# Zero products of TensorE in the gaps between the stages of a four-layer transformer: their number and the waits between them

**Trace summary.** How to read it: one execution, slowest core, us unless ns; L and a number is a source line. 1 busy time by engine, 2 the same in 40 slices (tenths; PEclk the granted TensorE clock), 3 DMA queues, 4 the chain that set the end, 5 groups by cost and what they waited for, 6 DMA issues and landing times.

```text
span 481.4 us, 10070 instructions; the slowest of 8 cores (475.4 to 481.4 us)
## 1 busy us (share of the span) xinstructions
PE 371.8 (77%) x3868; PEld 287.1 (60%) x3868; DVE 332.4 (69%) x760; ACT 282.9 (59%) x658; POOL 183.1 (38%) x118
## 2 busy tenths in 40 slices
PE   2688799768696599997859797676769777777866
PEld 1445466645585467775749686565456566664645
DVE  3757977857875457777687467899586359985843
ACT  1536678524827389993464547755282847863834
POOL 1737667312904539781530232560130330701010
PEclk9879989989889899999778899799785999897999
DMA  7944455310330507760210305400120213000000
GB/s 164 270 150 131 133 143 164 100 56 1 95 125 7 180 13 219 223 204 15 57 45 1 121 1 168 152 1 1 25 75 1 99 13 132 1 3 0 3 1 23
DMA packets 13479, 39.90 MB, mean 83 GB/s; under 512 B 1483, under 2 KB 4472, under 8 KB 13432
## 3 DMA queue, kind: packets, MB, share of 16 engines
q1 hardware_dynamic: 13432, 39.25, 27.4%
HBM read 38.99 MB, written 0.26 MB: 82 GB/s over the span
## 4 chain that ended last, share of the span: by engine, by line
PE 40%; DVE 32%; ACT 19%; issue 4%; DMA 2%; POOL 2%; SPq 0%; DVEq 0%; ACTq 0%; POOLq 0%
PE bank L564 11%; PE bank L566 10%; PE bank L565 10%; ACT probs L1024 6%; DVE turned L1100 5%; DVE neg_max L1261 5%; PE bank L816 3%; DVE keys L1148 3%; PE bank L731 2%; ACT turned L1032 2%; DVE mod_raw L1303 2%; DMA vec<-in_vectors 2%; ACT tall L1013 2%; ACT ff_w L928 2%; ACT bank L1013 2%
## 5 line engine op out<-in xcount | busy, mean ns | idle before, releaser
L1024 ACT ACTIVATE probs<-bank,neg_max 128x256 f32<-128x256 f32 (+1 forms) x256 | 85.2, 418 | 48.0 <-DVE neg_max L1261 47.3
L1261 DVE TENSOR_REDUCE neg_max<-bank 128x2 f32<-128x512 f32 (+1 forms) x96 | 58.8, 614 | 25.1 <-PE bank L566 24.1
L1100 DVE TENSOR_TENSOR turned<-bank,turned 128x512 f16<-128x512 f32 (+1 forms) x96 | 64.9, 676 | 14.6 <-ACT turned L1032 13.9
L816 PE MATMUL bank<-ident,probs 128*128 128x128 f32 (+1 forms) x384 | 65.0, 299 | 5.4 <-DVE turned L1100 3.4
L1494 POOL TENSOR_TENSOR rstd<-var_eps,minus_half 128x2 f32<-128x2 f32 (+1 forms) x15 | 9.7, 646 | 147.2 <-DVE var_eps L1117 147.2
L1032 ACT CAST turned<-bank 128x512 f16<-128x512 f32 (+1 forms) x96 | 57.1, 607 | 8.1 <-PE bank L816 8.1
L1472 POOL TENSOR_TENSOR self_w<-staging,self_w 128x1024 f16<-128x1024 f32 x18 | 39.0, 2167 | 47.5 <-ACT self_w L928 47.0
L816 PEld LDWEIGHTS bank<-ident,probs 128*128 128x128 f32 (+1 forms) x384 | 47.8, 158 | 13.3 <-issue 10.5
L1472 POOL TENSOR_TENSOR cross_w<-staging,cross_w 128x1024 f16<-128x1024 f32 (+1 forms) x21 | 43.8, 2085 | 29.3 <-ACT cross_w L928 28.6
L1472 POOL TENSOR_TENSOR ff_w<-staging,ff_w 128x1024 f16<-128x1024 f32 x18 | 38.4, 2132 | 32.4 <-ACT ff_w L928 31.9
L938 ACT ACTIVATE hidden<-bank,shift,gain 128x128 f32<-128x128 f32 x24 | 10.9, 455 | 66.0 <-PE bank L666 65.8
(11 more groups left out here) (196 smaller groups left out, 1248.0 us busy)
## 6 DMA issues: line engine op xcount, KB each, us to landing
staging<-in_w SPq DMA_DIRECT2D x58, 512.0 KB, 4.6
staging<-in_mod_w SPq DMA_DIRECT2D x11, 512.0 KB, 4.3
rows<-in_out_b SPq DMA_DIRECT2D x12, 128.0 KB, 4.5
x<-in_x SPq DMA_DIRECT2D x1, 256.0 KB, 2.9
staging<-in_w SPq DMA_DIRECT2D x1, 256.0 KB, 5.9
out_dram<-x SPq DMA_DIRECT2D x2, 128.0 KB, 1.7
cond<-in_cond SPq DMA_DIRECT2D x1, 128.0 KB, 3.9
cos_t<-in_cos_t SPq DMA_DIRECT2D x1, 128.0 KB, 7.7
```

Source lines behind the costliest of these rows:

```text
L816: last = nc.tensor.transpose(g[0:n, i * N + qt * P:i * N + (qt + 1) * P], probs[:, ring, at:at + n], ident[:])
L1024: last = nc.scalar.activation(probs[:, ring, r * w:(r + 1) * w], bank(st, ("scores", u))[:, r * w:(r + 1) * w], ACT.Exp, bias=neg_max[:, m ...
L1100: return nc.vector.tensor_tensor(o, src, high, ALU.subtract)
L1261: nc.vector.tensor_reduce(neg_max[:, (st.unit0 + u) % 4, 0:rows_n], s, AXX, ALU.max, negate=True)\
```

**Old kernel.**

- time, median of 3 runs: 483.47 us
- profiled execution, its own time: 483.21 us
- its span, slowest core: 481.4 us (475.4 to 481.4 over the cores)
- TensorE matmuls (PE): 371.8 us busy, 77%, 3868 instructions
- VectorE (DVE): 332.4 us, 69%
- ScalarE (ACT): 282.9 us, 59%
- GpSimd (POOL): 183.1 us, 38%
- mean granted clock of TensorE, by core: 0.894 to 0.917 of full speed
- chain that ended last: PE 40%, DVE 32%, ACT 19%, issue 4%, DMA 2%, POOL 2%
- zero products (L654): 62

**Computes.**

```python
def _ln(x, w, b):
    m = jnp.mean(x, axis=-1, keepdims=True)
    v = jnp.var(x, axis=-1, keepdims=True)
    return (x - m) * jax.lax.rsqrt(v + EPS) * w + b
...
mod = jax.nn.silu(time_emb) @ Wmod + bmod
sh1, sc1, sh2, sc2, sh3, sc3 = jnp.split(mod, 6, axis=-1)
h = _ln(x, ln1_w, ln1_b) * (1 + sc1[:, None, :]) + sh1[:, None, :]
qkv = h @ Wqkv + bqkv
q, k, v = jnp.split(qkv, 3, axis=-1)
x = x + _attn(q, k, v) @ Wos + bos
h = _ln(x, ln2_w, ln2_b) * (1 + sc2[:, None, :]) + sh2[:, None, :]
x = x + _attn(h @ Wq + bq, context @ Wk + bk, context @ Wv + bv) @ Woc + boc
h = _ln(x, ln3_w, ln3_b) * (1 + sc3[:, None, :]) + sh3[:, None, :]
x = x + jax.nn.gelu(h @ W1 + b1, approximate=False) @ W2 + b2
```

**Change tried.** The table is replaced: each of the eleven gaps gets the same 16 zero products in five groups. Ahead of the first transposes, 4 are issued at once, 3 after a wait until VectorE has added the residual (of the first token tile after a feed-forward stage, of the second otherwise), and 3 after a wait until the variance of the first tile is made. Behind the transposes of both tiles, 3 are issued at once, and 3 after a wait until ScalarE has taken the second bank of the first tile's transposes. Then the opening projections follow, behind their old waits. The gaps hold 176 zero products in all, in place of 54; the 8 ahead of stage 0 stay.

```diff
-IDLE = {("self", True): (1, 3), ("self", False): (4, 0), ("cross", True): (0, 0), ("cross", False): (5, 0),
-        ("ff", True): (8, 0), ("ff", False): (8, 0)}
+IDLE = {"add": 4, "stats": 3, "power": 3, "hidden": 3, "low": 3}
 IDLE_FIRST = 8
...
+            def pace_norm(st):
+
+                before, first = STAGES[st.index - 1], norm_index(st, 0)
+                keep_clock(st, ("h", 0, 0), IDLE["add"])
+                wait_taken(pe, before, ("out", 0 if before.kind == "ff" else TT - 1))
+                keep_clock(st, ("h", 0, 0), IDLE["stats"])
+                pe.wait_ge(var_eps_made, first)
+                keep_clock(st, ("h", 0, 0), IDLE["power"])
+
+            def pace_hidden(st):
+
+                what = st.opening[0]
+                keep_clock(st, what, IDLE["hidden"])
+                wait_taken(pe, st, ("h", 0, 1))
+                keep_clock(st, what, IDLE["low"])
+
             def turn_hidden(st, what):
                 tok = what[1]
                 if st.index == 0:
                     pe.wait_ge(zeros_set, 1)
                 elif tok == 0:
-                    keep_clock(st, ("h", 0, 0), IDLE[st.kind, st.big][0])
+                    pace_norm(st)
 
                 pe.wait_ge(xn_made, norm_index(st, tok))
...
             for st in STAGES:
-                keep_clock(st, st.opening[0], IDLE[st.kind, st.big][1] if st.index else IDLE_FIRST)
+                if st.index:
+                    pace_hidden(st)
+                else:
+                    keep_clock(st, st.opening[0], IDLE_FIRST)
                 for tok in range(TT):
                     for what in st.opening:
                         project(st, what, tok)
```

**Effect.** The kernel now needs 2.9% more time.

The kernel with the change took 496.34 us in the median of 4 runs (495.28 to 498.09). Its ratio to the kernel before is 1.029, with a 95% interval from 1.022 to 1.035: it is slower by about 14 us.

What follows compares the result with a forecast made beforehand. Each gap was taken as bound by a serial chain over VectorE, GpSimd, ScalarE and the transposes, not TensorE's throughput. Costs of about 12 us less 4 for the clock gave +8, taken as +6: 489.5 us, range 480 to 495.

Steps and rivals of the forecast that it cites:

- the mechanism of the cost: In gaps: the end waits for a serial chain; zero products, 0.215 us each, are free only while TensorE would idle.
- 4 us for the clock: Openings of stages 1, 4 and 5: half the low-clock time on TensorE's path returns, 1.2, 1.5 and 1.3 us.
- 2 us for hidden delay: Whole kernel: the sum of +8 us taken as +6, since later stages' other limits may hide some delay.
- 6.5 us on the gaps ahead of the self stages: Ahead of stages 6 and 9: added products cost 2.4 us each; ahead of stage 3 about 1.7.
- nothing for the feed-forward gaps: Ahead of feed-forward stages: no cost, as waits spread the new products over 1.65 us of TensorE idle time.
- 1.3 us each on the gaps ahead of cross stages 1 and 4: Ahead of stages 1 and 4: ten products take 2.15 us against 0.78 us idle, 2.6 us late for both.
- 2.7 us on the gaps ahead of stages 7 and 10: Ahead of stages 7 and 10: five more products cost 1.1 to 2.1 us, say 2.7 for the two.
- The rival: Attention steps: steadier activity keeps the clock up, returning 12 us or more, for about 478 us; no separate chance given.

**Why the prediction was wrong.**

The forecast was 489.5 us, in a range of 480 to 495, and most likely within 2%; the kernel took 496.34 us, 2.9% slower. The direction and the mechanism of the cost were right. What failed are the two amounts that were taken off the cost: 4 us for the clock and 2 us for hidden delay.

In what follows a gap is the stretch between two stages, in which a layer norm is made, counted from the second residual add to the first matmul of the next stage's opening projections; 1, 4, 7 and 10 are cross stages, 3, 6 and 9 self stages, and 2, 5, 8 and 11 feed-forward stages. Where nothing else is said, numbers are means over the eight cores.

**The main cause** of the slowdown is that zero products stand in TensorE's in-order stream ahead of the transposes and the opening products of a gap, at about 0.216 us each, where the serial norm chain leaves TensorE no idle time for them. The eleven gaps grew by 12.55 us, from 50.37 to 62.92. Taking the new waits out left the gaps at 63.4 us; making each zero product half as wide left them at 52.97 us; putting the zero products of before back into the three self gaps took 7.0 us out of them. The new waits without the added zero products left the gaps at 54.1 us, and most of that excess is the collision told below. The Trainium skill, in "TensorE: Matmul & The Clock Gate", section "Wait — 56ns, not 53.3ns?", gives 215.7 ns from start to start for 512 columns at the high clock; the trace agrees, with ten in 2.16 us.

**The costs by kind.** The prediction put 6.5 us on the gaps ahead of the self stages; 6.98 were measured, the best-sized term. It counted nothing for the feed-forward gaps, and they grew by 0.21 us. It put 1.3 us each on the gaps ahead of cross stages 1 and 4, for ten products behind little idle time. The queueing came close to that: 1.14 us ahead of stage 1 on the four cores whose clock was high in that gap (6.08 us, from 4.94), and 1.15 us ahead of stage 4 once GpSimd was kept out of the way. But the gaps grew by 1.75 and 2.31 us, as two things came on top. Ahead of stage 1 the other four cores had some low clock in the gap, and it took 7.4 to 7.6 us on them; ahead of stage 4 it was the collision. The prediction put 2.7 us on the gaps ahead of stages 7 and 10, where five products were to become ten, and 1.30 were measured: ahead of stage 7 five took 2.34 us before, at a granted clock of 0.50, and ten took 3.00 us after, at 0.77 (slowest cores). All costs came to 12.55 us where about 12 were forecast; that they are so close is in part luck, as terms that were too small and one that was too large cancelled.

**The step that failed first: the clock gives back 4 us.** The granted clock did rise where the prediction looked, to 1.00, 0.77 and 1.00 in the openings of stages 1, 4 and 5. Stage 5 shortened by 1.47 us (1.29 on the slowest cores), as forecast (1.3). But stages 1 and 4 together shortened by 0.81 us, not 2.7, and stage 10 grew by 1.40 us: on the slowest core its granted clock was 0.83 where the slowest core before had 1.00 throughout. All stages behind stage 0 gave back 1.29 us. Low-clock time did not vanish, it moved to other stretches: the mean clock over the cores was 0.907 before and 0.912 after. On the slowest core of each profile the low stretch around stage 1 lay in the opening before (0.70, with 1.00 in the gap) and in the gap after (0.57 from 98 to 104 us, with 1.00 in the opening). With the new products in the feed-forward gaps alone, stage 10 took 22.08 us as well; what decides where the low stretches fall there was not isolated and stays open.

In stage 4 the clock was high for the first tile's six opening products only. TensorE then idled for VectorE ahead of the second tile, 2.66 us after the change and 2.35 us before it, and from 239 to 243 us, at the end of the idle time and behind it, the granted clock on the slowest core was 0.58. With GpSimd's multiply held back so that VectorE was free, the idle time was 1.18 us, the granted clock over the first 5 us of the opening 1.00, and the stage took 33.63 us, 2.88 less than in the kernel before. The added zero products, which all stand ahead of the opening, did not return that time.

**The step that failed second: 2 us taken off because later stages would hide some delay.** No such hiding is seen. The norm chain is serial, and a late opening made the whole stage late: stages 3, 6 and 9, behind gaps that had grown by 1.9, 2.5 and 2.5 us, had the same length before and after within 0.4 us.

Together, the gaps' 12.55 us, less 1.29 us in the stages, plus 0.70 us in stage 0, which lies ahead of all gaps, make the 11.9 us by which the mean span rose; the forecast had 12 less 4 less 2.

**A step that was missing: the collision ahead of stage 4.** In that gap VectorE casts each token tile to its low half, while GpSimd multiplies weights. Before the change the first cast took 0.44 us; it had begun 0.12 us ahead of GpSimd's multiply. With the change the cast began 1.03 us behind the multiply's start and ended 0.28 us behind its end, 1.60 us long; the second cast took 2.08 us before and 2.56 us after. With GpSimd's multiply held back by a wait, both casts took 0.42 us, the gap was 1.16 us shorter and the stage 2.56 us shorter than with the change. The Trainium skill, in "SBUF — State Buffer", section "Who interferes with whom", says that a VectorE instruction with two inputs in SBUF contends with a GpSimd instruction that reads SBUF; both are of that kind here, and the trace agrees.

**A step that was missing: the slowest core.** The sum was made for one core. The mean span rose by 11.9 us, but the slowest core's by 14.9: it had the long form of the gap ahead of stage 1 (7.59 us), got nothing back in its stages (329.18 before, 329.26 after) and had a stage 0 that was 1.3 us longer. The span spread over the cores from 475.4 to 481.4 us before and from 485.4 to 496.3 after.

**The rival** that steadier activity would hold the clock up into the attention steps and return 12 us or more did not come about: the stages returned 1.29 us.

**What to carry to other kernels.**

Filler work on an in-order engine is free only as far as that engine idles in that very gap, so count idle time gap by gap, subtract what the filler takes, and charge the rest in full to a serial chain. Waits ahead of the filler made it no cheaper here: the gaps took 63.4 us without them and 62.9 with them. The clock that filler is to hold up is worth only what the following stretch spends on that engine, net of low stretches that appear elsewhere; so look first at what the engine waits for in a stretch of low clock, as it may be another engine. Look beside a moved instruction for what another engine starts within a fraction of a microsecond.

**What the runs showed of the hardware that was not expected.**

- A VectorE subtract of two SBUF inputs, 0.42 to 0.44 us by itself, took 1.60 and 2.56 us beside GpSimd's multiplies of 2.3 to 2.5 us each. A few hundredths of a microsecond decide: begun 0.03 us ahead of the multiply, in the kernel with half-width products, it took 0.43 us; begun 0.05 us behind it, in the kernel with the new waits alone, it took 2.57 us.
- Three waits in a row with no zero products behind them started TensorE's transposes 0.67 us after the start of VectorE's normalise in place of 0.47 us, although the first two were satisfied over 1 us earlier.
- The low clock was not removed by more activity in the gaps but appeared in other stages: stage 10 took 20.3 us on six cores before, at a granted clock of 1.00, and about 22.1 us on all cores after, at 0.83.
